# A transformer layer on one core: q's projections moved in front of the turn between attention steps, and score pieces begun at slot 12 of 48

## The chip, the cores and the metric

The kernel runs on one core of a Trainium2 chip. The metric is the device time of one execution in microseconds (us). Three runs of the kernel before gave 988.01, 996.21 and 1002.54 us; the median is 996.21 us.

## The reference, cut to what matters

One layer: token embedding with a low-rank term, layer norm, causal attention with a residual, layer norm, a quantised feed-forward block with a residual. The change touches attention alone:

```python
qkv = jnp.einsum('btc,fc->btf', x, W_qkv)        # x: 2 x 1024 x 512, 16 heads of 32
q, k, v = jnp.split(qkv, 3, axis=-1)
att = jnp.einsum('bhqd,bhkd->bhqk', q, k) / sqrt(32)
att = softmax(where(causal, att, -inf))
out = jnp.einsum('bhqk,bhkd->bhqd', att, v)
```

## The kernel before, in words

Three stages follow each other: `prepare` (weights, embedding, first layer norm), `attend` and `feed`. Each engine runs its own list of instructions in order and waits on semaphores; the lists are unrolled from common Python loops, so the place of a piece in the loop is its place on every engine.

`attend` goes over 8 halves i: four groups of four heads, two sequences each. Each half has two kinds of work, and the kernel does one kind for half i (`now`) while it does the other for half i + 1 (`ahead`).

- Attention of `now`: 12 steps, each of a block of 128 keys against up to 512 queries (4 steps for the first 512 queries, 8 for the second). A step has 4 slots, so a half has 48 slots. In slots 0 and 1 of a step PE makes transposed scores for two heads each (L961, `scoresT`), DVE masks those on the diagonal (L1101), and ACT takes the exponential (L1012, `probs`). In slot 2 PE multiplies the step before it by v (L923, `values`), and POOL adds its probabilities into a running sum (L860). Sums over keys are the denominators (L935 on PE, a copy by ACT at L1032, four reciprocals on DVE at L1095). Those of the second 512 queries are made after the turn to the next half, at its slot 0, ahead of everything else in that slot.
- Preparation of `ahead`, in pieces, each of which fills one of three PSUM banks (`work`, `NB = 3`), used in turn: projections k, q, v, two pieces each of 12 matmuls of 512 columns (L884), copied out by ACT (L979, L989) and, for k and q, split into a high and a low part by DVE (L1047); two pieces `vt` that turn v (L897); in every second half four pieces `w` that turn the next group's weights (L891, ACT L982, DVE L1052); 48 pieces `s`, score blocks whose row maximum DVE takes (L906, then L1062 or L1067); and two pieces `m` that turn the maxima (L910), behind a short DVE chain (L1074, L1077, L1080). A DMA then puts the maxima into `q_stack`, for which the first scoresT of the next half waits.

Between the split of k and q and the first `s` piece stand DMAs that copy the parts into `k_stack` and `q_stack` (L760): 4 on SP's queue and 8 on POOL's for k, then 12 on SP's for q. PE waits for all of them at `s` piece 0. ACT waits for k's copies before it writes v over k's buffer.

The two pieces in `FIRST` are prepared before slot 0 (before the turn's denominators). The others stand at the slots of a table, behind that slot's attention work: `Q_SLOTS`, `V_SLOTS` (v, v, vt, vt), w from the slot after the last of `V_SLOTS`, and s from `FIRST_SCORES` on, spread evenly up to slot 45. The pieces m stand at slot 47. Half 0 is prepared with no attention beside it, and half 7 runs with no preparation beside it. The `feed` weights are loaded over `xT` from the last `vt` group on (L782), behind the wait for v's last projection.

## Time and profile before

| what | before |
|---|---|
| median of 3 runs | 996.21 us |
| the profiled execution's own time | 988.3 us |
| its span in the profile | 986.5 us |
| mean granted TensorE clock | 0.919 |
| attention with preparation beside it (7 halves) | 216 to 674 us of the span |
| half 7 alone | 674 to 733 us |

The page's busy shares are means over three stages with different limits. The rows below come from the middle stage. Windows are given in us from the span's start; a window's row says how much of it each engine was busy. PE's busy time contains matmuls whose start overlaps the end of the one before.

### The profile page before, as it was taken

What the parts mean: (1) busy time and instruction counts of PE and PEld (TensorE: products, weight loads), DVE (VectorE), ACT (ScalarE), POOL (GpSimd) and SP (SyncE); (2) the same over time, 40 slices, a digit from 0 to 9 for tenths busy, and PEclk for the clock granted to TensorE, in tenths of its full rate; (3) what the DMA queues carried; (4) which work ended last, traced back from release to release, by engine and by line L of the source; (5) the groups of instructions that cost most, each with busy time, mean ns of one, the idle gap of its engine ahead of it and who ended that gap; (6) DMA issues with size and microseconds to landing.
All of it is one profiled execution on the core that took longest, in us unless ns stands there. A gap on an engine that the chain in (4) does not pass through costs nothing. (4 is left out here: it accounts for less than half of the span.)

```text
span 986.5 us, 11463 instructions
## 1 busy us (share of the span) xinstructions
PE 751.1 (76%) x3670; PEld 429.8 (44%) x3685; DVE 682.1 (69%) x1412; ACT 415.9 (42%) x613; POOL 541.4 (55%) x383
## 2 busy tenths in 40 slices
PE   2554555788889898898888898986727889888864
PEld 0222224556455465464554554643214445544431
DVE  3999994372965836738649467495213999999993
ACT  2333332105425235235153352543414677777753
POOL 3968854104746727647549385584741256555542
PEclk9999999859989789799899998997759899999996
DMA  6334452506023042050150320660004111120000
GB/s 194 86 99 142 141 171 76 128 2 160 0 58 94 11 119 54 12 131 9 30 154 12 78 63 13 168 263 8 12 27 144 43 57 52 54 65 22 23 21 33
DMA packets 43822, 74.70 MB, mean 76 GB/s; under 512 B 9453, under 2 KB 20871, under 8 KB 43639
## 3 DMA queue, kind: packets, MB, share of 16 engines
q1 hardware_dynamic: 38375, 59.85, 20.5%
q0 software_dynamic: 5392, 14.16, 5.7%
q8 instruction: 29, 0.48, 0.2%
q14 instruction: 26, 0.21, 0.1%
HBM read 31.63 MB, written 16.92 MB: 49 GB/s over the span
## 5 line engine op out<-in xcount | busy, mean ns | idle before, releaser
L860 POOL TENSOR_TENSOR attn_probs<-attn_probs 128x2048 f32<-128x2048 f32 (+3 forms) x80 | 259.6, 3244 | 128.4 <-ACT attn_probs L1012 73.6
L1012 ACT ACTIVATE attn_probs<-attn_scoresT 128x1024 f32<-128x1024 f32 (+1 forms) x192 | 149.6, 811 | 194.6 <-DVE attn_scoresT L1101 139.7
L906 PE MATMUL attn_work<-attn_k_stack,attn_q_stack 96*128 96x512 f32 (+3 forms) x384 | 143.9, 441 | 29.2 <-DVE attn_part_max L1062 13.0
L884 PE MATMUL attn_work<-xT,attn_w 128*128 128x512 f32 x576 | 150.8, 417 | 1.3 <-DVE attn_w L1052 1.3
L1062 DVE CUSTOM_DVE_ANT_0 attn_work<-attn_work,attn_mask_keys 128x128 f32<-128x128 f32 (+3 forms) x256 | 122.0, 499 | 26.5 <-PE attn_work L906 26.1
L884 PEld LDWEIGHTS attn_work<-xT,attn_w 128*128 128x128 f32 x576 | 115.1, 203 | 34.9 <-issue 9.8
L906 PEld LDWEIGHTS attn_work<-attn_k_stack,attn_q_stack 96*128 96x128 f32 x384 | 77.3, 207 | 119.6 <-DVE attn_part_max L1062 47.8
L961 PE MATMUL attn_scoresT<-attn_q_stack,attn_k_stack 98*128 98x512 f32 (+3 forms) x384 | 107.6, 374 | 20.7 <-ACT attn_probs L1012 19.8
L1453 PE MATMUL feed_gu<-xT,feed_xT 128*128 128x352 bf16 x512 | 84.1, 319 | 24.9 <-DVE feed_gu_sb L1357 24.9
L1101 DVE TENSOR_TENSOR attn_scoresT<-attn_scoresT,attn_mask_queries 128x256 f32<-128x256 f32 x128 | 54.2, 434 | 65.3 <-PE attn_scoresT L961 65.2
L923 PE MATMUL attn_outT<-attn_probs,attn_v 128*32 128x512 f32 (+3 forms) x768 | 91.3, 552 | 5.8 <-ACT attn_out_copy L1025 3.3
L1067 DVE TENSOR_REDUCE attn_part_max<-attn_work 128x1 f32<-128x512 f32 x128 | 86.8, 678 | 12.4 <-PE attn_work L906 12.0
L961 PEld LDWEIGHTS attn_scoresT<-attn_q_stack,attn_k_stack 98*128 98x128 f32 x384 | 67.4, 199 | 53.1 <-ACT attn_probs L1012 34.1
L1047 DVE TENSOR_TENSOR attn_qk<-attn_work,attn_qk 128x512 fp32r<-128x512 f32 x32 | 22.1, 691 | 84.4 <-ACT attn_qk L979 84.4
L1095 DVE RECIPROCAL attn_rdenom<-attn_rdenom 128x128 f32<-128x128 f32 x64 | 57.0, 925 | 25.5 <-ACT attn_rdenom L1032 25.5
L1453 PEld LDWEIGHTS feed_gu<-xT,feed_xT 128*128 128x128 bf16 x512 | 48.8, 99 | 58.3 <-DVE feed_gu_sb L1357 32.8
L531 PE MATMUL prep_lora<-prep_lb,prep_lrowT 16*128 16x512 f32 x32 | 33.1, 1136 | 47.2 <-ACT prep_lrowT L486 47.2
L838 POOL TENSOR_TENSOR attn_go<-onesf 128x1 f32<-128x1 f32 x8 | 1.5, 192 | 113.9 <-DVE attn_qk L1047 113.9
L1442 PE MATMUL feed_proj<-feed_woT,feed_attn_in 128*128 128x512 f32 x128 | 58.7, 601 | 1.6 <-DVE feed_h L1372 0.9
L1357 DVE SCALAR_TENSOR_TENSOR feed_gu_sb<-feed_gu,feed_x_scale,xT 128x1408 f32<-128x1408 f32 x32 | 53.7, 1677 | 4.8 <-PE feed_gu L1453 4.8
L979 ACT ACTIVATE attn_qk<-attn_work 128x512 fp32r<-128x512 f32 x32 | 19.1, 596 | 85.1 <-PE attn_work L884 85.1
L341 POOL TENSOR_TENSOR prep_rounded<-prep_scaled,prep_magic 128x512 bf16<-128x512 f32 (+1 forms) x26 | 40.6, 1561 | 11.8 <-DVE prep_scaled L403 11.2
(115 smaller groups left out, 1156.6 us busy)
## 6 DMA issues: line engine op xcount, KB each, us to landing
attn_q_stack<-attn_qk SPq DMA_DIRECT2D x96, 128.0 KB, 2.5
attn_k_stack<-attn_qk POOLq DMA_DIRECT2D x64, 128.0 KB, 4.7
h_scratch<-prep_hid SPq DMA_DIRECT2D x16, 256.0 KB, 2.1
attn_k_stack<-attn_qk SPq DMA_DIRECT2D x32, 128.0 KB, 3.9
attnT_scratch<-attn_attnT SPq DMA_DIRECT2D x16, 256.0 KB, 2.6
feed_attn_in<-attnT_scratch SPq DMA_DIRECT2D x16, 256.0 KB, 2.8
feed_h_in<-h_scratch SPq DMA_DIRECT2D x16, 256.0 KB, 3.1
out_dram<-feed_y SPq DMA_DIRECT2D x16, 256.0 KB, 2.0
```

Of the source, the lines that this page charges most:

```text
L860: pool.tensor_tensor(sums_at(s), sums_at(s), probs[:, PROBS_SLOT[s], :, 0:nq], ALU.add).then_inc(probs_added, 1)
L884: mm = pe.matmul(bank[:, :], w[:, y, wp, kc, :], xT[:, xp, kc, b * S + c * C:b * S + (c + 1) * C], start=(m == 0 and kc == 0), stop=(m == ...
L906: mm = pe.matmul(bank[:, 0:nk], q_stack[b][0:3 * HD, h, t * P:(t + 1) * P], k_stack[b][0:3 * HD, h, k0:k0 + nk], start=True, stop=True)
L923: mm = pe.matmul(outT[h * HD:(h + 1) * HD, q0 - c * C:q0 - c * C + nq], v[b][:, j, h * HD:(h + 1) * HD], probs[:, PROBS_SLOT[s], h, 0:nq], ...
L961: mm = pe.matmul(scoresT[hp][:, h2, 0:nq], k_stack[b][0:3 * HD + 2, h, j * P:(j + 1) * P], q_stack[b][0:3 * HD + 2, h, q0:q0 + nq], start= ...
L1012: act.activation(probs[:, PROBS_SLOT[s], hp * 2:hp * 2 + 2, 0:nq], scoresT[hp][:, :, 0:nq], ACT.Exp, scale=SM_SCALE).then_inc(probs_made, 1)
L1062: dve.tensor_tensor_reduce(out=work[u][:, 0:nk], in0=work[u][:, 0:nk], in1=mask_keys[:, C - nk:C], scale=-1.0, scalar=3.0e38, op0=ALU.add, ...
L1067: dve.tensor_reduce(part_max[:, k0 // C, h, t:t + 1], work[u][:, 0:nk], AX_X, ALU.max, negate=True).then_inc(work_free[u], 1)
L1095: dve.reciprocal(rdenom[:, cols], rdenom[:, cols]).then_inc(rdenom_made, 1)
L1101: dve.tensor_tensor(block, block, mask_queries[:, :].unsqueeze(1).to_broadcast([P, 2, P]), ALU.add).then_inc(scoresT_masked, 1)
L1442: mm = pe.matmul(proj[:, :], attn_in[:, u, k, :], woT[:, k, :], start=(k == 0), stop=(k == KC - 1))
L1453: mm = pe.matmul(gu[:, k, 0:GC], xT[:, m % 2, kc, :], wguT[:, kc, begin:begin + GC], start=(kc == 0), stop=(kc == KC - 1))
```

## The change

The pieces of q join `FIRST`; v and vt move from slots 6, 9, 12, 14 to 16, 23, 30, 34, and w with them from 15 to 18 to 35 to 38; the s pieces start at slot 12 in place of 19 and still end at slot 45. The number and the shape of all instructions stay as they are.

```diff
     STACKED = [("q", (0, 1, 2)), ("k", (0,)), ("k", (1, 2))]
     RQ = 4
-    Q_SLOTS = [0, 1]
-    V_SLOTS = [6, 9, 12, 14]
-    FIRST_SCORES = 19
+    V_SLOTS = [16, 23, 30, 34]
+    FIRST_SCORES = 12
...
-    FIRST = MAKE_V[:NC]
+    FIRST = MAKE_V[:2 * NC]
...
-        for slot, piece in zip(Q_SLOTS + V_SLOTS, MAKE_V[NC:]):
+        for slot, piece in zip(V_SLOTS, MAKE_V[2 * NC:]):
             at[slot].append(piece)
```

On PE at the turn into half 3 (work is projections and score pieces, scoresT the attention's own scores), before:

```order
L910 MATMUL attn_work<-identf,attn_neg_max_parts 32x128 x2
L923 MATMUL attn_outT<-attn_probs,attn_v 32x128 x4
L884 MATMUL attn_work<-xT,attn_w 128x512 x24
L935 MATMUL attn_work<-attn_probs,onesf 32x512 x4
L961 MATMUL attn_scoresT<-attn_q_stack,attn_k_stack 128x512 x2
L884 MATMUL attn_work<-xT,attn_w 128x512 x12
L961 MATMUL attn_scoresT<-attn_q_stack,attn_k_stack 128x512 x2
L884 MATMUL attn_work<-xT,attn_w 128x512 x12
L961 MATMUL attn_scoresT<-attn_q_stack,attn_k_stack 128x384 x4
L923 MATMUL attn_outT<-attn_probs,attn_v 32x512 x4
L884 MATMUL attn_work<-xT,attn_w 128x512 x12
L961 MATMUL attn_scoresT<-attn_q_stack,attn_k_stack 128x256 x4
```

The same place on PE in the changed kernel (its line numbers are lower by one):

```order
L909 MATMUL attn_work<-identf,attn_neg_max_parts 32x128 x2
L922 MATMUL attn_outT<-attn_probs,attn_v 32x128 x4
L883 MATMUL attn_work<-xT,attn_w 128x512 x48
L934 MATMUL attn_work<-attn_probs,onesf 32x512 x4
L960 MATMUL attn_scoresT<-attn_q_stack,attn_k_stack 128x512 x4
L960 MATMUL attn_scoresT<-attn_q_stack,attn_k_stack 128x384 x4
L922 MATMUL attn_outT<-attn_probs,attn_v 32x512 x4
L960 MATMUL attn_scoresT<-attn_q_stack,attn_k_stack 128x256 x4
L922 MATMUL attn_outT<-attn_probs,attn_v 32x384 x4
L960 MATMUL attn_scoresT<-attn_q_stack,attn_k_stack 128x128 x2
L905 MATMUL attn_work<-attn_k_stack,attn_q_stack 128x128
L905 MATMUL attn_work<-attn_k_stack,attn_q_stack 128x256
```

All four k and q pieces now stand ahead of the denominators, and between the denominators and the first score piece PE has attention's matmuls alone.

On DVE at the same turn, before (L1047 splits k and q, L1101 masks):

```order
L1087 COPY attn_max_rows<-attn_work 32x128 x2
L1047 TENSOR_TENSOR attn_qk<-attn_work,attn_qk 128x512 x2
L1095 RECIPROCAL attn_rdenom<-attn_rdenom 128x128 x4
L1101 TENSOR_TENSOR attn_scoresT<-attn_scoresT,attn_mask_queries 128x2x128
L1047 TENSOR_TENSOR attn_qk<-attn_work,attn_qk 128x512
L1101 TENSOR_TENSOR attn_scoresT<-attn_scoresT,attn_mask_queries 128x2x128
L1047 TENSOR_TENSOR attn_qk<-attn_work,attn_qk 128x512
L1101 TENSOR_TENSOR attn_scoresT<-attn_scoresT,attn_mask_queries 128x2x128 x6
```

And changed:

```order
L1086 COPY attn_max_rows<-attn_work 32x128 x2
L1046 TENSOR_TENSOR attn_qk<-attn_work,attn_qk 128x512 x4
L1094 RECIPROCAL attn_rdenom<-attn_rdenom 128x128 x4
L1100 TENSOR_TENSOR attn_scoresT<-attn_scoresT,attn_mask_queries 128x2x128 x7
L1061 ISA attn_work,attn_part_max<-attn_work,attn_mask_keys 128x128
```

The four reciprocals still stand ahead of the first mask.

On PE in slots 22 to 25 of the changed kernel, where v's second piece now stands:

```order
L922 MATMUL attn_outT<-attn_probs,attn_v 32x512 x4
L905 MATMUL attn_work<-attn_k_stack,attn_q_stack 128x512
L934 MATMUL attn_work<-attn_probs,onesf 32x512 x4
L883 MATMUL attn_work<-xT,attn_w 128x512 x12
L905 MATMUL attn_work<-attn_k_stack,attn_q_stack 128x512
L960 MATMUL attn_scoresT<-attn_q_stack,attn_k_stack 128x512 x2
L905 MATMUL attn_work<-attn_k_stack,attn_q_stack 128x128
```

The 12 matmuls of v stand between two score pieces, which before no projection did.

## Rows read from the trace of the kernel before

**Rows 1.** The page, section 1: busy us (share of the span) x instructions.

```profile
PE 751.1 (76%) x3670; PEld 429.8 (44%) x3685; DVE 682.1 (69%) x1412; ACT 415.9 (42%) x613; POOL 541.4 (55%) x383
```

**Rows 2.** Windows, halves 1 to 4: length, busy PE, PEld, DVE, ACT, POOL, clock, DMA.

```profile
281.52:347.14 65.62, 58.79 (x295) 35.03 (x291) 41.32 (x113) 25.02 (x36) 38.98 (x21) 0.89 0.23 57
347.14:417.55 70.41, 61.87 (x307) 37.26 (x303) 43.80 (x117) 26.65 (x40) 38.98 (x21) 0.89 0.25 64
417.55:480.59 63.04, 55.43 (x295) 33.35 (x291) 41.22 (x113) 25.02 (x36) 38.99 (x21) 0.96 0.24 60
480.59:546.99 66.40, 57.63 (x307) 35.30 (x303) 43.21 (x117) 26.55 (x40) 39.02 (x21) 0.96 0.26 68
```

**Rows 3.** Windows within half 3: up to the first score piece, score pieces, tail.

```profile
424.50:445.60 21.10, 19.96 (x117) 13.56 (x116) 8.42 (x15) 10.30 (x17) 12.36 (x13) 1.00 0.67 162
445.60:476.45 30.85, 27.42 (x145) 14.04 (x140) 28.76 (x89) 13.14 (x17) 24.66 (x8) 1.00 0.03 10
476.45:480.59 4.14, 1.10 (x11) 0.41 (x11) 3.35 (x9) 0.38 (x1) 1.96 (x2) 0.72 0.00 0
```

**Rows 4.** Timeline of PE, half 3: start, us, instruction [idle before <-releaser].

```profile
416.62 0.41 PE L910 MATMUL attn_work<-identf,attn_neg_max_parts 128*32 128x128 f32 x2 [3.07 <-DVE attn_neg_max_parts L1080]
...
417.55 7.03 PE L884 MATMUL attn_work<-xT,attn_w 128*128 128x512 f32 x24
...
426.07 2.91 PE L884 MATMUL attn_work<-xT,attn_w 128*128 128x512 f32 x12
...
433.70 0.62 PE L961 MATMUL attn_scoresT<-attn_q_stack,attn_k_stack 98*128 98x384 f32 x2 [1.14 <-ACT attn_probs L1012]
...
438.58 2.91 PE L884 MATMUL attn_work<-xT,attn_w 128*128 128x512 f32 x12
```

**Rows 5.** Timelines of DVE, SP, PE: q's last split, its copies, first score pieces (halves 0, 4).

```profile
177.13 0.69 DVE L1047 TENSOR_TENSOR attn_qk<-attn_work,attn_qk 128x512 fp32r<-128x512 f32 x1 [2.03 <-ACT attn_qk L979]
...
177.91 8.19 SPq L760 DMA_DIRECT2D attn_q_stack<-attn_qk  x12
...
189.25 2.40 PE L906 MATMUL attn_work<-attn_k_stack,attn_q_stack 96*128 96x128 f32 x6 [4.41 <-issue]
...
445.64 0.49 PE L906 MATMUL attn_work<-attn_k_stack,attn_q_stack 96*128 96x128 f32 x2
```

**Rows 6.** Timeline of PE, half 7: denominators at the turn, steps 1 and 3.

```profile
673.91 1.93 PE L935 MATMUL attn_work<-attn_probs,onesf 128*32 128x512 f32 x8
...
681.36 1.92 PE L961 MATMUL attn_scoresT<-attn_q_stack,attn_k_stack 98*128 98x384 f32 x4 [3.35 <-ACT attn_probs L1012]
...
687.13 0.83 PE L961 MATMUL attn_scoresT<-attn_q_stack,attn_k_stack 98*128 98x128 f32 x4
```

**Rows 7.** Window of the same stretch of half 7.

```profile
673.97:688.00 14.03, 9.73 (x48) 3.85 (x44) 6.15 (x12) 5.84 (x8) 2.73 (x1) 0.67 0.01 2
```

**Rows 8.** Timeline of PE, half 3, among the score pieces.

```profile
446.60 0.57 PE L906 MATMUL attn_work<-attn_k_stack,attn_q_stack 96*128 96x384 f32 x2
447.01 0.66 PE L961 MATMUL attn_scoresT<-attn_q_stack,attn_k_stack 98*128 98x512 f32 x2
447.51 0.46 PE L906 MATMUL attn_work<-attn_k_stack,attn_q_stack 96*128 96x512 f32 x2
...
453.02 1.06 PE L923 MATMUL attn_outT<-attn_probs,attn_v 128*32 128x512 f32 x8
454.01 0.39 PE L906 MATMUL attn_work<-attn_k_stack,attn_q_stack 96*128 96x256 f32 x1
```

**Rows 9.** Groups of DVE instructions, 417 to 481 us: count, busy us, mean ns, idle.

```profile
L1095 DVE RECIPROCAL attn_rdenom<-attn_rdenom 128x128 f32<-128x128 f32 x8 | 7.2, 927 | 0.3 <-ACT attn_rdenom L1032 0.3
L1101 DVE TENSOR_TENSOR attn_scoresT<-attn_scoresT,attn_mask_queries 128x256 f32<-128x256 f32 x16 | 6.8, 436 | 6.6 <-PE attn_scoresT L961 6.6
```

**Rows 10.** SP's timeline and a window: the loads for the feed stage.

```profile
636.58 0.44 SPq L782 DMA_DIRECT2D xT<-wguT_scratch  x1
...
655.00:660.00 5.00, 3.83 (x20) 1.81 (x19) 4.83 (x18) 1.94 (x2) 2.89 (x2) 1.00 0.48 184
```

**Rows 11.** Window of half 0's score pieces, before any attention.

```profile
190.00:215.00 25.00, 22.92 (x47) 12.73 (x45) 24.23 (x80) 0.00 (x0) 0.00 (x0) 0.50 0.00 0
```

## The prediction

> **What bounds the kernel now.** I read the page's busy shares first: PE leads with 751 us of 986 [rows 1], but that is a mean over three stages, so the next view is the windows of single halves of attention, where alone the change acts. A half runs from k's first projection matmul to the next half's. Halves with the w pieces take 70.4 and 66.4 us, those without 65.6 and 63.0 [rows 2]. In the 63.04 us of half 3, PE is busy 55.4, DVE 41.2, POOL 39.0 and ACT 25.0. PE is the nearest bound, yet 7.6 us of it are idle. Half 3 in its parts says where. Call T the time since the first k matmul, at 417.55. Up to the first score piece at T = 28.1 [rows 4, 5] PE is nearly full: 1.1 us idle of 21.1 behind k's pieces [rows 3]. From there to T = 58.9 DVE is the limit: busy 28.8 of 30.9 us, while PE idles 3.4 us. In the tail PE waits 3.1 us for the chain that ends in neg_max_parts [rows 4]. So the half is PE-bound, then DVE-bound, and the change mixes the two parts: score pieces earlier, v's projections among them.
>
> **The change part by part: the top.** k's 24 matmuls take 7.0 us [rows 4], q's 2 x 2.9. The denominators so start at T = 12.8 in place of 7.0. Behind them come DVE's four reciprocals, then the first mask, the exponential, and only then PE's scores of step 1. Before, q's pieces lay under that chain, and the trace leaves 1.1 us of it bare [rows 3, 4]. That cover is gone. What the bare chain costs is seen in half 7, which has no preparation beside it: from denominators to the scores of step 1 it takes 7.45 us, to those of step 3 (slot 12) 13.2 us [rows 6]. That puts slot 12 at T = 26.0 at the latest; half 7 ran its matmuls at a granted clock of 0.67 [rows 7], between the levels 1.2 and 2.4 GHz, and at the upper level I estimate 2 to 3 us less. A second wait ends at about the same time. q_stack's 12 copies can start after q's last split. In half 0, where k and q also come back to back, piece 0 started 11.4 us after that split's end (189.25 - 177.82) [rows 5]. The split now ends at T = 14.3 (12.8 and 1.5 us for ACT's copy and DVE's split), so piece 0 comes at T = 25.7. I take that value: it does not depend on the clock. Score pieces thus start 2.4 us earlier than now, not the 7 slots that the table suggests. In these 12.9 us PE has 5.1 us of work: denominators 1.0, three steps of scores 2.3, two of values 1.8 (a values step of full width takes 0.99, a pair of scores 0.50 [rows 8]). So 7.8 us are idle, 6.7 more than now.
>
> **The score stretch.** What has moved in: v 2 x 2.9, vt about 0.8, the rest of steps 3 and 4. A score piece costs PE 0.2 us (two in 0.41) [rows 8]; I use 0.22. On DVE, 28.8 us busy less four reciprocals (3.6) and six masks (2.6) [rows 3, 9] leave 22.5, so 0.47 a piece. By sections:
> - Slots 12 to 22: 16 pieces 3.5, v 2.9, scores 2.3, values 1.9: PE 10.6. DVE has 8.3. PE sets 10.6.
> - Slots 23 to 34: denominators 1.0, v 2.9, values 3.0, scores 3.0, vt 0.8, 17 pieces 3.7: PE 14.4. DVE has 17 x 0.47, four reciprocals and two masks: 12.4. But while PE is at denominators and v, 3.9 us, no score piece comes, and the three banks hold only 3 x 0.47 = 1.4 us of DVE work. DVE then stands still for 2.5: 14.9.
> - Slots 35 to 46: PE 7.2; DVE 15 x 0.47 and six masks: 9.7. DVE sets 9.7.
>
> The sum is 35.2, so slot 46 ends at T = 60.9 against 58.9: +2.0 a half, and the tail's DVE chain stays as it is, since DVE is again behind. Seven halves: **+14 us**. The ends for one half: -1.0, if PE alone counted (32.2 us from T = 25.7), and +4, if also the first v piece stops DVE (2.5 us more, of which PE's slack in that section takes a part).
>
> **Smaller terms.** The w pieces cost 3.4 us a half now (66.4 against 63.0). At slots 35 to 38 their ACT copy stands behind the exponentials of step 9 and their DVE split ahead of score pieces, in the section that DVE sets. Three halves, 0 to 2 us each: **+3**. Half 0: 25 us of score pieces, DVE busy 24.2 at a granted clock of 0.50, 1.2 GHz [rows 11]. v's pieces lay under the wait for q_stack before; now each stops DVE for its 2.9 us (5.8 at the lower clock) less 1.4: 3 to 9, **+5**. The feed loads start at 636.6, T = 26, and are through by about 657.5 [rows 10], 21 us. From slot 30, T = 47 by the sections, they end at T = 68, when SP has the maxima's copy for half 7 to send at 64; half 7 has no k or q to cover a late copy. 0 to 5, **+1.5**. SP's other DMAs keep their order, and POOL, with 39 us of adds and the like in 63, begins them late by the same few us but closes the 2 us holes it has: 0, hidden under PE; if that fails the exponentials of steps 9 to 11 are late.
>
> **The clock.** Behind the tail's idle time the clock falls: 0.72 in the tail window [rows 3], and k's matmuls take 0.29 us each where q's take 0.24 [rows 4]. The new idle time at the top is like the stretch of half 7 at 0.67 [rows 7]; a similar 1.2 us a half is the upper end, 0 the lower. I take **+5** in all. Against that, halves 1 and 2 are 2.6 and 4.0 us longer than halves 3 and 4 at a mean clock of 0.89 against 0.96 [rows 2]; denser PE work may take half of it away: **-3**.
>
> The Trainium skill, "TensorE: Matmul & The Clock Gate", HAM oscillation, has the same rule, that idle gaps of PE bring its clock down. By it the full clock term would come in every half, +8 in place of +5; the sum would be 3 us higher.
>
> **Sum.** 14 + 3 + 5 + 1.5 + 5 - 3 = 25.5. Against the profiled execution, 988.3 us (span 986.5), that is 1014. That execution is the fast end of the three; the median is 7.9 us above it, and I add the same: **1021 us**, 2.5% more. A difference under 2%, 20 us, I count as no change.
>
> **The rivals.**
> - *The score stretch takes it all back* (no change). DVE is fed at every moment but v's, so PE's idle 3.4 us and the roughly 3 us by which DVE's pace stretches score pieces go: -1 to +0.5 a half, with the small terms +3 to +12 in all: about 1002. For it: PE's load is only 55 of 63 us. Against: the sections do not mix, 9.7 us of DVE work remain behind the last v. Chance 0.31.
> - *Faster.* The one mechanism is that DVE never runs dry: three banks suffice if PE's order lets score pieces queue up before v, and DVE comes to slot 47 with no backlog. Then the half ends at T = 57.9, the tail's wait of 3.1 us shrinks by some 1.5, and the slow clock of halves 1 and 2 goes. 7 x -2.5 - 6.6 + 8 = -16, or -24 without the terms of half 0: 972 to 980. It decides when DVE's backlog at v exceeds 2.9 us; the three banks hold 1.4, which speaks against. The Trainium skill, "Perfetto Trace Analysis", Optimization Strategy, says that interleaving regimes with different limits may improve performance; that is this rival. Chance 0.07.
> - *The clock stays low into the score stretch.* v's first piece and the steps around it at 1.2 GHz cost up to 4 us a half: +28 on top of 20, 1044. For it: half 7's 0.67 [rows 7] and the slow clock of halves 1 and 2. Against: 12.8 us of dense projections just before. Chance 0.10.
>
> My forecast has 0.52, with its own range 1008 to 1035.
>
> **How the numbers follow.** The forecast and the clock rival lie mostly above 1016: slower 0.5. The tie and the lower third of the forecast: same 0.43. Faster 0.07. The range that leaves out most of the faster rival and the worst of the clock: 988 to 1040. It takes in -1.0 a half with no clock term below, and +4 a half above.
>
> **What would show it.** After, a half without w should have 48 projection matmuls in one run of about 12.8 us; PE idle of 6 to 8 us between denominators and the first score piece, put down to ACT's probs and to q_stack's copies; score piece 0 at T = 25 to 26; DVE idle of 2 to 3 us at the second v piece; and the tail's wait still near 3 us. Halves should be 65 us, not 63. The prediction is wrong if q_stack's copies land sooner, if DVE has no hole at v, or if the clock's mean over a half moves by more than 0.04.

## The result, and the profile after

The changed kernel takes 1057.3 us (median of 4 runs, 1048.6 to 1064.2) against 997.8 us for the kernel before in runs beside it: a ratio of 1.0605, 95% interval 1.0488 to 1.0723. Measured once more, beside other runs of the kernel before, it came out at 1053.95 against 994.33, ratio 1.062 [1.0546, 1.0693]. It is slower by some 60 us, where the forecast was 25 and the range ended at 1040. The profiled execution has a span of 1058.7 us at a mean granted clock of 0.879; before it was 986.5 us at 0.919. That profiled execution before is the fastest of its kernel's four (988.0 against the median of 997.8), so the spans differ by 72 us where the medians differ by 60.

Busy times after, from the page's first part (as [rows 1]):

```profile
PE 784.9 (74%) x3685; PEld 445.5 (42%) x3685; DVE 693.0 (65%) x1412; ACT 420.6 (40%) x613; POOL 541.3 (51%) x383
```

Beside [rows 1] this splits the growth of the span, 72.2 us. PE does the same instructions and is busy 33.8 us longer with them (the trace before lacks the records of 15 matmuls behind attention, about 1 us). The other 38.4 us are PE standing still. This is bookkeeping and not yet a cause: PE can also work slowly where something else sets the pace. ACT and POOL have hardly changed.

Where it is: the m pieces (the end of each preparation) start at 226.08, 305.24, 374.81, 452.47, 521.91, 601.26, 673.31 and 745.16 us, against 215.88, 280.42, 346.04, 416.62, 479.49, 546.13, 609.06 and 672.97. So half 0's preparation ends 10.2 us later, but its q copies are already sent 2.9 us later (180.81 against 177.91 [rows 5]), ahead of anything that the change moves; 7.3 us are its own. Halves 0, 2 and 4, which carry the w pieces, are longer by 14.6, 7.1 and 12.7 us; halves 1, 3, 5 and 6 by 4.0, 6.6, 9.1 and 7.9. From the last m piece to the end it is 313 us in both.

The windows of halves 1, 3, 4 and 5 after, with the columns of [rows 2]:

```profile
306.33:375.91 69.58, 58.69 (x295) 34.68 (x291) 43.07 (x113) 25.67 (x36) 39.03 (x21) 0.89 0.23 54
453.57:523.01 69.44, 58.37 (x295) 34.51 (x291) 43.27 (x113) 25.48 (x36) 39.01 (x21) 0.89 0.23 54
523.01:602.36 79.35, 66.50 (x306) 39.43 (x303) 44.51 (x117) 27.43 (x40) 38.91 (x21) 0.80 0.22 57
602.36:674.41 72.05, 61.26 (x295) 36.54 (x291) 43.20 (x113) 25.69 (x36) 38.98 (x21) 0.83 0.22 52
```

Half 3 went from 63.0 to 69.4 us: PE busy 55.4 to 58.4, idle 7.6 to 11.1, clock 0.96 to 0.89. Half 4, with w, went from 66.4 to 79.4: busy 57.6 to 66.5, idle 8.8 to 12.9, clock 0.96 to 0.80. In half 4 PE's longer busy time is two thirds of the growth.

Half 3 after in its three parts (as [rows 3]): up to the first score piece, the score pieces, the tail.

```profile
453.57:479.54 25.97, 21.58 (x91) 13.99 (x87) 8.53 (x14) 8.23 (x12) 6.33 (x10) 0.78 0.55 123
479.54:517.30 37.76, 35.60 (x196) 20.11 (x195) 29.82 (x91) 16.59 (x22) 28.64 (x10) 1.00 0.04 15
517.30:523.01 5.71, 1.19 (x15) 0.41 (x11) 4.92 (x9) 0.66 (x2) 4.04 (x3) 0.71 0.00 0
```

The first score piece comes at T = 26.0. The score stretch takes 37.8 us, in which PE is busy 35.6 and DVE 29.8 at a full clock. Before, DVE was busy 28.8 of 30.9. Over the whole stretch PE is now the busier engine, but not in every part of it. Cut at the prediction's slots (12 to 22, 23 to 34, 35 to 46), the stretch is:

```profile
479.54:491.34 11.80, 11.24 (x64) 6.60 (x63) 8.03 (x28) 5.62 (x8) 6.38 (x5) 1.00 0.07 24
491.34:508.08 16.74, 15.67 (x82) 8.65 (x82) 12.84 (x34) 7.37 (x9) 13.47 (x3) 1.00 0.00 0
508.08:517.30 9.22, 8.70 (x52) 4.85 (x51) 8.95 (x29) 3.59 (x6) 8.79 (x3) 1.00 0.09 31
```

In the first part PE sets the pace, in the last DVE does. The middle part holds DVE's longest stop; from that stop's end at 495.63 us to the end of the stretch DVE is busy 21.0 of 21.7 us. The tail is 5.7 us, before 4.1.

The timeline of PE in half 3 after (start, us, instruction, idle before):

```profile
453.57 13.34 PE L883 MATMUL attn_work<-xT,attn_w 128*128 128x512 f32 x48
466.84 1.06 PE L934 MATMUL attn_work<-attn_probs,onesf 128*32 128x512 f32 x8
467.83 1.20 PE L960 MATMUL attn_scoresT<-attn_q_stack,attn_k_stack 98*128 98x512 f32 x4
473.42 1.92 PE L960 MATMUL attn_scoresT<-attn_q_stack,attn_k_stack 98*128 98x384 f32 x4 [4.39 <-ACT attn_probs L1011]
475.27 1.94 PE L922 MATMUL attn_outT<-attn_probs,attn_v 128*32 128x512 f32 x8
477.14 1.22 PE L960 MATMUL attn_scoresT<-attn_q_stack,attn_k_stack 98*128 98x256 f32 x4
478.29 1.03 PE L922 MATMUL attn_outT<-attn_probs,attn_v 128*32 128x384 f32 x8
479.26 0.44 PE L960 MATMUL attn_scoresT<-attn_q_stack,attn_k_stack 98*128 98x128 f32 x2
479.54 0.44 PE L905 MATMUL attn_work<-attn_k_stack,attn_q_stack 96*128 96x128 f32 x2
...
482.39 2.97 PE L883 MATMUL attn_work<-xT,attn_w 128*128 128x512 f32 x12
...
492.34 3.02 PE L883 MATMUL attn_work<-xT,attn_w 128*128 128x512 f32 x12
...
498.07 1.00 PE L905 MATMUL attn_work<-attn_k_stack,attn_q_stack 96*128 96x512 f32 x3
498.91 0.63 PE L960 MATMUL attn_scoresT<-attn_q_stack,attn_k_stack 98*128 98x512 f32 x2
...
521.91 0.58 PE L909 MATMUL attn_work<-identf,attn_neg_max_parts 128*32 128x128 f32 x2 [4.52 <-DVE attn_neg_max_parts L1079]
```

All projections of k and q stand in one run; the bare chain costs one wait of 4.4 us; the score pieces start right behind slot 12's scores with no wait of their own. Three score pieces (of 512, 384 and 512 columns) take 0.84 us from their start to the next row's (498.07 to 498.91), 0.28 each. Summed in this way, and without PE's waits, the 48 pieces of the stretch hold PE for 14.3 us, 0.30 each. In the kernel before the same sum is 14.1.

DVE in the same half, the three places where it waits over 1 us among the score pieces, and the end of its chain:

```profile
485.63 0.69 DVE L1066 TENSOR_REDUCE attn_part_max<-attn_work 128x1 f32<-128x512 f32 x1 [2.52 <-PE attn_work L905]
...
491.45 0.70 DVE L1061 CUSTOM_DVE_ANT_0 attn_work<-attn_work,attn_mask_keys 128x512 f32<-128x512 f32 x1 [1.13 <-PE attn_work L905]
...
495.63 0.69 DVE L1066 TENSOR_REDUCE attn_part_max<-attn_work 128x1 f32<-128x512 f32 x1 [3.42 <-PE attn_work L905]
...
518.73 1.48 DVE L1073 TENSOR_TENSOR attn_neg_max<-attn_part_max 128x32 f32<-128x32 f32 x1
520.24 1.29 DVE L1076 CAST attn_neg_max_parts<-attn_neg_max 128x32 fp32r<-128x32 f32 x1
521.57 0.19 DVE L1079 TENSOR_TENSOR attn_neg_max_parts<-attn_neg_max,attn_neg_max_parts 128x32 f32<-128x32 f32 x1
```

Both v pieces stop DVE. Ahead of the second stop PE is at the denominators and v for 3.85 us (491.34 to 495.19), and DVE is idle for 3.42 of them: the banks held about 0.4 us of work for it. Over all seven halves DVE's wait for score pieces at its reduce (16 of a half's 48 pieces) grew from 12.0 to 52.0 us (groups by line; the last column is the idle time ahead of them and its releaser), after:

```profile
L1066 DVE TENSOR_REDUCE attn_part_max<-attn_work 128x1 f32<-128x512 f32 x112 | 76.5, 683 | 52.7 <-PE attn_work L905 52.0
```

and before:

```profile
L1067 DVE TENSOR_REDUCE attn_part_max<-attn_work 128x1 f32<-128x512 f32 x112 | 75.8, 677 | 12.1 <-PE attn_work L906 12.0
```

### The profile page after: what moved, and what is told of

Read it like the earlier page. It is cut to its first block and busy times, and to the rows that moved or that the text cites. A ratio compares the mean times of both kernels' runs of the same rounds, so it can differ in the third digit from the quotient of the medians.

```text
span 1058.7 us, 11478 instructions
## 1 busy us (share of the span) xinstructions
PE 784.9 (74%) x3685; PEld 445.5 (42%) x3685; DVE 693.0 (65%) x1412; ACT 420.6 (40%) x613; POOL 541.3 (51%) x383
## 5 line engine op out<-in xcount | busy, mean ns | idle before, releaser
L859 POOL TENSOR_TENSOR attn_probs<-attn_probs 128x2048 f32<-128x2048 f32 (+3 forms) x80 | 259.4, 3242 | 190.9 <-PE attn_outT L922 143.8
L905 PE MATMUL attn_work<-attn_k_stack,attn_q_stack 96*128 96x512 f32 (+3 forms) x384 | 150.7, 441 | 43.7 <-DMA attn_q_stack<-attn_qk 20.5
L883 PE MATMUL attn_work<-xT,attn_w 128*128 128x512 f32 x576 | 159.5, 439 | 1.5 <-DVE attn_w L1051 1.3
L960 PE MATMUL attn_scoresT<-attn_q_stack,attn_k_stack 98*128 98x512 f32 (+3 forms) x384 | 117.8, 409 | 41.0 <-ACT attn_probs L1011 40.1
L883 PEld LDWEIGHTS attn_work<-xT,attn_w 128*128 128x128 f32 x576 | 124.0, 218 | 39.0 <-issue 9.8
L960 PEld LDWEIGHTS attn_scoresT<-attn_q_stack,attn_k_stack 98*128 98x128 f32 x384 | 76.3, 227 | 90.2 <-ACT attn_probs L1011 74.9
L922 PE MATMUL attn_outT<-attn_probs,attn_v 128*32 128x512 f32 (+3 forms) x768 | 100.3, 602 | 5.0 <-ACT attn_out_copy L1024 2.5
L1100 DVE TENSOR_TENSOR attn_scoresT<-attn_scoresT,attn_mask_queries 128x256 f32<-128x256 f32 x128 | 55.4, 439 | 55.4 <-PE attn_scoresT L960 55.3
L1094 DVE RECIPROCAL attn_rdenom<-attn_rdenom 128x128 f32<-128x128 f32 x64 | 57.0, 926 | 25.5 <-ACT attn_rdenom L1031 25.5
L1452 PEld LDWEIGHTS feed_gu<-xT,feed_xT 128*128 128x128 bf16 x512 | 48.8, 99 | 58.4 <-DVE feed_gu_sb L1356 33.0
L1481 PE MATMUL feed_down<-xT,feed_tT 128*128 128x512 bf16 x176 | 44.8, 407 | 5.4 <-ACT feed_tT L1298 5.4
```

The source lines that it names most:

```text
L859: pool.tensor_tensor(sums_at(s), sums_at(s), probs[:, PROBS_SLOT[s], :, 0:nq], ALU.add).then_inc(probs_added, 1)
L883: mm = pe.matmul(bank[:, :], w[:, y, wp, kc, :], xT[:, xp, kc, b * S + c * C:b * S + (c + 1) * C], start=(m == 0 and kc == 0), stop=(m == ...
L905: mm = pe.matmul(bank[:, 0:nk], q_stack[b][0:3 * HD, h, t * P:(t + 1) * P], k_stack[b][0:3 * HD, h, k0:k0 + nk], start=True, stop=True)
L922: mm = pe.matmul(outT[h * HD:(h + 1) * HD, q0 - c * C:q0 - c * C + nq], v[b][:, j, h * HD:(h + 1) * HD], probs[:, PROBS_SLOT[s], h, 0:nq], ...
L960: mm = pe.matmul(scoresT[hp][:, h2, 0:nq], k_stack[b][0:3 * HD + 2, h, j * P:(j + 1) * P], q_stack[b][0:3 * HD + 2, h, q0:q0 + nq], start= ...
L1094: dve.reciprocal(rdenom[:, cols], rdenom[:, cols]).then_inc(rdenom_made, 1)
```

## The experiments

Each ratio is to the kernel before, run beside it on the same chip. Diffs start from the changed kernel unless it is said that they start from the kernel before; `...` stands for lines left out.

### Which of the two moves costs

**q alone in front**: q stays in `FIRST`, v and the score pieces go back to where they were in the kernel before.

```diff
-    V_SLOTS = [16, 23, 30, 34]
-    FIRST_SCORES = 12
+    V_SLOTS = [6, 9, 12, 14]
+    FIRST_SCORES = 19
```

> The kernel before with one part of the change: q's pieces in FIRST. v, vt, w and the score pieces stay at slots 6 to 14, 15 to 18 and from 19. Theory GAP (the loss comes from the turn, where PE has nothing to put under the bare chain reciprocals, mask, exponential): v at slot 6 cannot start before step 1 is through, about 20 us after k's first matmul, so the first score piece comes at 32 us in place of 28, +4 us a half, 7 halves: about 1025 us. Theory AMONG (the loss comes from v's pieces standing between score pieces, which leave DVE without work): nothing of it is here, so at most +7 us: 998 to 1005 us.

Measured 1029.35 us, ratio 1.0361 [1.0312, 1.041]. The wait for the first exponential stands in full here too:

```profile
354.90 12.63 PE L883 MATMUL attn_work<-xT,attn_w 128*128 128x512 f32 x48
...
374.05 1.92 PE L960 MATMUL attn_scoresT<-attn_q_stack,attn_k_stack 98*128 98x384 f32 x4 [4.39 <-ACT attn_probs L1011]
```

Moving q alone costs 36 us, near the 1025 us of GAP: 3.2 us a half more wait (4.39 against 1.14 [rows 3, 4]), the rest slower or later work behind it. In the halves without w the first score piece comes at T = 33.6 to 34.8, and the score stretch is as long as before.

**q back, the rest moved** (diff from the kernel before).

```diff
-    V_SLOTS = [6, 9, 12, 14]
-    FIRST_SCORES = 19
+    V_SLOTS = [16, 23, 30, 34]
+    FIRST_SCORES = 12
```

> The other part of the change alone: v, vt at slots 16, 23, 30, 34, w at 35 to 38, score pieces from slot 12, but q's pieces at slots 0 and 1 as before. GAP: the turn is as before, so about as before, 990 to 1005 us. AMONG: the score stretch is that of the changed kernel, 38 us and a tail of 5.7 us in a half without w, and starts at 28 us, when q_stack's copies land: 71 to 72 us a half, 1045 to 1065 us.

Measured 1070.36, ratio 1.0734 [1.0697, 1.0771]. This is above AMONG's range. With q at slots 0 and 1 the score pieces come at T = 27.1, 1.0 us earlier than before. PE stands idle for 5.9 us ahead of them, for q_stack's copies, since v no longer fills that time. The granted clock is 0.50 in the 4.5 us that follow and 0.66 at v's first piece, which takes 4.19 us in place of 2.97. So this kernel's loss of 73 us holds a wait besides v among the score pieces, and the two moves do not add up (36 and 73 us against 60 together).

**v in the gap** (v's pieces back in the part without score pieces; w goes with them to slots 12 to 15).

```diff
-    V_SLOTS = [16, 23, 30, 34]
+    V_SLOTS = [2, 6, 9, 11]
```

> q's pieces in front and score pieces from slot 12 as changed, but v and vt at slots 2, 6, 9, 11, under the bare chain of the turn and ahead of the score pieces, w at 12 to 15. AMONG: score pieces start at 26 us as in the changed kernel and take 31 us with a tail of 4 us as before, 61 us a half in place of 63: about 985 us. GAP: the chain at the turn still costs, halves of 67 us or more: above 1020 us.

Measured 1015.93, ratio 1.019 [1.0135, 1.0244]: between the two theories. The half from 429.98 us:

```profile
429.98:459.78 29.80, 27.57 (x122) 19.24 (x119) 8.43 (x14) 9.69 (x15) 9.62 (x12) 0.86 0.50 116
459.78:491.54 31.76, 29.41 (x165) 14.89 (x163) 29.57 (x91) 15.08 (x19) 24.94 (x8) 1.00 0.03 10
491.54:497.49 5.95, 1.20 (x14) 0.41 (x10) 5.16 (x9) 0.66 (x2) 4.50 (x3) 0.61 0.00 0
```

The stretch is back to 31.8 us and near DVE's pace. The top is 3.8 us longer than after, since v now fills it and more, and the tail is as long as after, where AMONG had 4 us. Moving only v's four pieces (and w behind them) gives back 41 of the 60 us, so v's pieces among the score pieces are the larger part of the loss.

### The score stretch

**v's matmuls cut to a third** (each v piece makes only the first of its three terms, 4 matmuls in place of 12).

```diff
-                terms = [(0, 0), (0, 1), (1, 0)]
+                terms = [(0, 0), (0, 1), (1, 0)] if kind != "v" else [(0, 0)]
...
```

> The changed kernel with v's pieces cut to 4 of their 12 matmuls (the low parts' terms of v are left out). Theory AMONG, in the form RING (a projection between score pieces stops DVE for its own length less the 1.4 us of work that three banks hold): v now takes 1.0 us, less than 1.4, so DVE's holes of 2.5 and 3.4 us behind the two v pieces vanish, and a half loses 4 to 6 us: 1015 to 1030 us. Rival (DVE stands because the bank of v is held by ACT's copy behind the exponentials): holes of 1.5 us and more stay, and a half loses 2 us or less: 1043 us or more.

Measured 1034.09, ratio 1.0402 [1.0368, 1.0435]. DVE's waits of over 0.6 us around the two v pieces (470.27 and 480.20 us) are:

```profile
471.69 0.69 DVE L1066 TENSOR_REDUCE attn_part_max<-attn_work 128x1 f32<-128x512 f32 x1 [0.70 <-PE attn_work L905]
...
474.47 0.69 DVE L1066 TENSOR_REDUCE attn_part_max<-attn_work 128x1 f32<-128x512 f32 x1 [1.69 <-PE attn_work L905]
...
479.31 0.70 DVE L1061 CUSTOM_DVE_ANT_0 attn_work<-attn_work,attn_mask_keys 128x512 f32<-128x512 f32 x1 [1.12 <-PE attn_work L905]
...
481.67 0.69 DVE L1066 TENSOR_REDUCE attn_part_max<-attn_work 128x1 f32<-128x512 f32 x1 [1.60 <-PE attn_work L905]
```

The pieces are 1.8 us shorter (1.15 and 1.20 against 2.97 and 3.02 us), and the holes behind them go from 2.52 to 0.70 and from 3.42 to 1.60: each shrinks by v's shortening and does not vanish. The wait of 1.69 is another: there PE waited 1.70 us for ACT's copy of v out of its bank, which is the rival's mechanism, at one place of a half. A ring with 1.4 us of work in it would have hidden the first v piece, of 1.15 us, altogether, and left 0.6 us of the second hole (denominators and v, 2.0 us). It holds only 0.3 to 0.4 us: DVE takes each piece nearly as it comes. So the form RING failed, and the time lies between its range and the rival's. The 20 us (by the ratios) that this kernel gains lie near the 25 us (14 x 1.8) by which PE's work in the stretch shrank.

### The halves with w

**w at slots 24 to 27.**

```diff
-                at[V_SLOTS[-1] + 1 + n].append(piece)
+                at[24 + n].append(piece)
```

> The changed kernel with its four w pieces at slots 24 to 27 in place of 35 to 38. Halves with w were 7 to 15 us longer than before the change, those without 4 to 9. Theory W-LATE (at slots 35 to 38 w's split on DVE waits for ACT behind the exponentials of step 9, in a section that DVE sets): the three halves lose 5 to 8 us each, 1057 - 20 = 1037 us. Rival (it is the load of the next weights between k's and q's copies, and the clock): no change beyond 5 us.

Measured 1050.36, ratio 1.0557 [1.0522, 1.0592]; its halves with w are 77.8, 75.9 and 76.9 us. They were 79.2, 77.7 and 79.4, so the place of w is worth 1.4 to 2.5 us a half; W-LATE asked for 5 to 8.

**The 768 KB load of the next weights behind q's copies** on SP's queue, where before it stood between k's and q's.

```diff
                 stack(sp, b, "qk".index(kind))
+            if kind == "q" and c == NC - 1 and b == 1:
+                if not isinstance(g, int) or g < G - 1:
+                    load_w(g + 1)
...
-            if kind == "q" and c == 0 and b == 1:
-                if not isinstance(g, int) or g < G - 1:
-                    load_w(g + 1)
```

> The changed kernel with the 768 KB load of the next group's weights issued behind q's 12 copies in place of ahead of them. Theory QUEUE (between k's and q's copies the load shares 16 DMA engines that are at a share of 0.9 and more, and puts off the first score piece from 26.0 to 28.6 us in the three halves that have it): 2.6 us less in each of three halves, about 1049 us. Rival (the load is not what those halves lose): 1057 us within 3.

Measured 1041.9, ratio 1.0488 [1.0453, 1.0524]. Its w halves are 73.5, 73.6 and 74.9 us, against 78.7 on the mean for the changed kernel, and two of the four others came out 3 us shorter, too; the gain of 12 us (by the ratios) is above QUEUE's 8. In the changed kernel the w halves' first score piece comes at T = 28.3 to 29.0, in the others at 25.6 to 26.3; with the late load it is 24.9 to 25.9 in the w halves. SP's timeline of half 4 in the changed kernel, and PE's wait for q_stack's copies behind it:

```profile
531.84 3.37 SPq L759 DMA_DIRECT2D attn_k_stack<-attn_qk  x4
535.25 0.59 SPq L768 DMA_DIRECT2D w_rows<-in_L_attn_W_qkv_dram  x1
537.27 8.71 SPq L759 DMA_DIRECT2D attn_q_stack<-attn_qk  x12
...
551.58 0.77 PE L905 MATMUL attn_work<-attn_k_stack,attn_q_stack 96*128 96x128 f32 x2 [3.13 <-issue]
```

The last of these copies landed at 551.49 us, 28.5 us after k's first matmul. Before, the same load stood at the same place in the queue and q's copies landed at T = 28.6 in half 4, but v's and w's matmuls filled the time: PE's idle time just ahead of the first score piece was 0.2 us there.

**w's copy and split cut to one column a row**, in the changed kernel and in the kernel before.

```diff
-                act.activation(w[:, :, 0, c, :], work[u][:, 0:3 * P].rearrange("p (y c) -> p y c", c=P),
+                few = P if isinstance(i, int) and i < 0 else 1
+                act.activation(w[:, :, 0, c, 0:few], work[u][:, 0:3 * P].rearrange("p (y c) -> p y c", c=P)[:, :, 0:few],
```

and the same in DVE's subtraction.

> The changed kernel, with ACT's copy and DVE's split of each w piece inside attention cut to one column of each row (the next groups' weights stay those of the first; matmuls, pieces, load and waits stay). Theory PIECES: what makes the halves with w pieces 6 to 10 us longer than the others (77.7 to 79.4 against 69.4 to 72.1) is the work of these pieces on ACT and DVE in the section that DVE sets, with PE waiting behind it: three halves shorter by 4 us or more each, 1045 or below. Rival LOAD: it is the 768 KB load and the later q_stack copies behind it, with the low clock that follows; then only the removed busy time itself can go, under 1.5 us a half, 1053 to 1060.

Measured 1047.02, ratio 1.0546 [1.0463, 1.063], beside the changed kernel once more:

> The changed kernel once more, as the base for the single edits of this call: 1050 to 1062 us. If it comes out at 1050 or below, the guard of the adds alone (1050.67) has bought nothing at all.

at 1053.95. The 7 us between them lie between the two expectations, nearer to PIECES. In the profiled executions the w halves shrank from 78.2, 78.6 and 79.2 us to 74.8, 75.2 and 75.5, 3.5 each, where PIECES asked for 4 or more and LOAD for under 1.5; the others stayed within 0.2.

> The same cut of w's copy and split in the kernel before. There the w pieces stand at slots 15 to 18, in the part that PE sets. PIECES gives under 1 us a half (996 against 998); if the three halves lose 2 us or more each, DVE and ACT set the pace there too: 990 or below.

Measured 987.3, ratio 0.9956 [0.9916, 0.9997]: 7 us here as well by the medians, 4 by the ratio, where the second of the two outcomes asked for 990 or below. The profiled execution is the slowest of its ten (996.88), and its w halves are 69.0, 64.4 and 68.7 us, no shorter on the mean than the kernel before's 67.2, so where those 4 to 7 us lie I cannot say. The excess of the w halves over the others in the changed kernel is 8.6 us (3.4 before): 3.5 are w's work on ACT and DVE, 3.4 the load (the excess that the late load removes), and 1.7 are left, if the two add. The granted clock is part of all of these: in the changed kernel's three w halves PE was busy 37 us of the score stretches at the lower clock, in the other four 15.

### The tail

**POOL's adds of the last two steps cut to one column** (the sums of those steps are incomplete).

```diff
-                pool.tensor_tensor(sums_at(s), sums_at(s), probs[:, PROBS_SLOT[s], :, 0:nq], ALU.add
+                few = 1 if s >= NS - 2 else nq
+                pool.tensor_tensor(sums_at(s)[:, :, 0:few], sums_at(s)[:, :, 0:few],
+                                   probs[:, PROBS_SLOT[s], :, 0:few], ALU.add
...
```

> The changed kernel with POOL's adds of steps 10 and 11 cut to one column of each head (the denominators then lack the rest). Theory PORT (DVE's small chain at the tail is held up while POOL works: 3.0 to 3.3 us in place of 1.6, its 128x32 operations taking 1.2 to 1.9 us each): the chain takes 0.5 to 1 us, the wait before the pieces m falls by 1.5 to 2.5 us a half, 8 halves: about 1042 us. Rival BACKLOG (the tail is long since DVE comes late to it): the chain's operations keep their lengths, 1057 us within 4.

Measured 1042.28, ratio 1.0497 [1.0458, 1.0535]. PE's wait for the chain fell from 26.2 to 15.4 us in all (22.6 in the kernel before), 1.4 a half. The chain's three instructions take 0.19, 0.18 and 0.19 us in every half.

**The adds behind the chain** (step 11's in the kernel before, as in this diff; steps 10 and 11 in the changed kernel, with `s >= 10`).

```diff
                 pool.wait_ge(probs_made, i * 2 * NS + 2 * s + 2)
+                if s >= 11 and i + 1 < 2 * G:
+                    pool.wait_ge(neg_max_made, (i + 1) * 3 + 3)
```

> The kernel before, with one wait added: POOL starts the add of step 11 only when DVE's chain for the maxima of the next half is through. The trace shows that chain's first operation at 1.05 us a time where it takes 0.19 with POOL idle. Theory PORT: 0.9 us less in each of 7 halves and some clock, 985 to 991 us against 995 of the kernel before, 0.5 to 1% faster. Rival (the add only moves, and the exponential or the denominators then wait for it): same within 0.3% or slower.

Measured 987.33, ratio 0.9956 [0.9929, 0.9983]: a little faster than the kernel before, inside PORT's range. PE's wait for the chain is 15.4 us in all, before 22.6. In DVE's timeline the chain is:

```profile
481.68 0.19 DVE L1076 TENSOR_TENSOR attn_neg_max<-attn_part_max 128x32 f32<-128x32 f32 x1
481.90 0.18 DVE L1079 CAST attn_neg_max_parts<-attn_neg_max 128x32 fp32r<-128x32 f32 x1
482.12 0.19 DVE L1082 TENSOR_TENSOR attn_neg_max_parts<-attn_neg_max,attn_neg_max_parts 128x32 f32<-128x32 f32 x1
```

> The changed kernel with the same wait for POOL's adds of steps 10 and 11, the computation whole. Theory PORT: as small_adds, which cut those adds, 1042 us within 4. Rival (in small_adds it was the missing POOL work that gave the time, not the free DVE chain): 1052 us or more.

Measured 1050.67, ratio 1.0589 [1.0547, 1.0631]. PE's wait for the chain is 13.0 us in all, half of what it was, but the time is only 3 us under the changed kernel's 1053.95, within its runs' spread, and between the two outcomes named. The trace shows where a part of the gain goes. The last m piece starts at 730.40 us, 12 to 15 us earlier than in the changed kernel's two profiled executions (742.22 and 745.16). From there to the end it is 319.1 us in place of 313.5: at the turn into half 7 no projections stand ahead of the denominators, and they wait for the adds that the guard put off.

```profile
734.25 1.94 PE L936 MATMUL attn_work<-attn_probs,onesf 128*32 128x512 f32 x8 [2.69 <-POOL attn_probs L861]
```

The rest of those 5.6 us lies in the first matmuls of `feed`.

**The best of the v-in-gap order**: v at 2, 6, 9, 11, the late load and the guard together.

> The change with its three losses taken away: v and vt at slots 2, 6, 9, 11 as in v_in_gap, the weights' load behind q's copies, and POOL's adds of steps 10 and 11 behind the chain. Theory (the three losses are separate): v_in_gap's 1016 us less about 10 for the load less 12 to 18 for the chain (2.8 us a half there, which become 0.6): 988 to 996 us, within 1% of the kernel before. Rival (they overlap, and the turn's bare chain with its slow clock stays): 1000 to 1010 us.

Measured 1002.35, ratio 1.0108 [1.0077, 1.0138]. That is in the rival's range: the three losses overlap. Here too it is 319.4 us from the last m piece to the end. Even without those 6 us, an estimate of 996 against 992, q in front would not be faster than the kernel before.

### The clock

**Filler matmuls in the gap** (three added pieces at slots 1, 7 and 10: 12, 4 and 4 matmuls, results thrown away).

```diff
+        for n, slot in enumerate([1, 7, 10]):
+            at[slot].append(("x", n))
...
```

> The changed kernel with filler matmuls in the turn's gap: a piece of 12 at slot 1 and pieces of 4 at slots 7 and 10, whose results nobody reads (DVE copies one column of each). PE's own work grows by about 4.8 us a half. Theory CLOCK (the gap brings the granted clock down to 1.2 GHz, and v's first piece and the attention steps around it then cost 2 to 4 us a half): the mean clock rises above 0.90 and the time falls to 1035 to 1050 us. Rival (the gap costs by its length alone): clock as it was or no shorter time, 1057 us or up to 15 us more.

Measured 1054.36, ratio 1.0617 [1.0577, 1.0658]. The mean clock rose from 0.879 to 0.909, the time stayed, as the rival had it. Its half 4, the one in which the changed kernel's clock was lowest:

```profile
520.95:597.55 76.60, 66.36 (x326) 40.19 (x322) 44.48 (x120) 27.46 (x40) 39.01 (x21) 0.90 0.23 59
```

PE is busy 66.4 us as in the changed kernel, 5.9 of them with the 20 fillers: the other matmuls take 60.5 in place of 66.5. The clock gives back 6 us of PE's time in that half, and the fillers cost as much as it gives. The half is 2.8 us shorter; the mean of all seven is 73.5 us against 73.8 and 74.2 in the changed kernel's two profiled executions.

**Six filler matmuls in the tail of the guarded kernel before**, where PE waits anyway.

```diff
+                if c == 0 and i >= 1:
+                    pe.wait_ge(probs_made, (i - 1) * 2 * NS + 2 * NS - 1)
+                    for kc in range(6):
+                        pe.matmul(scoresT[0][:, 0, :], q_stack[b][0:3 * HD, 0, 0:P], k_stack[b][0:3 * HD, kc % 4, 0:C],
+                                  start=True, stop=True)
                 pe.wait_ge(neg_max_made, i * 3 + 3)
```

> The kernel before, with POOL's last add behind neg_max_parts and six added matmuls of 512 columns on PE in the tail, into a bank that is free, before the m pieces. Their results are thrown away. Theory CLOCK: the idle tail costs k's matmuls their upper clock (0.29 us against 0.24 each, 24 of them, 1.2 us a half): 8 us less than with the guard alone, 979 to 983. Rival: the clock does not follow so small a filler, or the fillers themselves delay the m pieces: 987 or more.

Measured 981.16, ratio 0.986 [0.9819, 0.99]; the guard alone had 0.9956, so by the ratios the filler is worth 9 us, by the medians 6. PE's timeline there:

```profile
348.69 1.66 PE L914 MATMUL attn_scoresT<-attn_k_stack,attn_q_stack 96*128 96x512 f32 x6
350.76 0.39 PE L917 MATMUL attn_work<-identf,attn_neg_max_parts 128*32 128x128 f32 x2 [0.41 <-DVE attn_neg_max_parts L1087]
...
351.44 5.75 PE L886 MATMUL attn_work<-xT,attn_w 128*128 128x512 f32 x24
```

and with the guard alone:

```profile
352.62 0.52 PE L912 MATMUL attn_work<-identf,attn_neg_max_parts 128*32 128x128 f32 x2 [2.09 <-DVE attn_neg_max_parts L1082]
...
353.66 6.92 PE L886 MATMUL attn_work<-xT,attn_w 128*128 128x512 f32 x24
```

k's 24 matmuls take 5.75 us in place of 6.92. So it is, within 0.03 us, in four of the seven halves; in the other three they take 6.4 to 7.0, and all seven together 42.9 us in place of 49.8. Those 6.9 us are close to what the version gains over the guard alone. It is 1.4% faster than the kernel before.

## Why the prediction was wrong

It had the direction and the first mechanism, and less than half of the size. The seven halves grew by 62 us in the profiled executions: 6.9 a half in those without w (48 in all seven), where the stretch and the clock together were to give 16, and 14 more for w, where 3 were forecast. By its own terms:

- **The top of the half: right in its time, not in its working.** Score piece 0 was put at T = 25.7 and came at 26.0; k and q at 12.8 us took 13.3. But PE was to have 5.1 us of work and 7.8 us idle in the gap. It had 8.3 us of work and 4.4 idle, at a granted clock of 0.73 (window 466.84 to 479.54). The estimate priced the gap's scores and values at their speed among dense work. The copies landed at T = 25.5, as forecast, but half 3's first score piece waited for PE's own slower chain and not for them. That both ended within half a microsecond of each other is luck.
- **The score stretch: the step that failed.** The sum took a score piece at 0.22 us of PE, from two short rows of [rows 8]. The 48 pieces of [rows 3]'s own stretch give 0.29, and 0.30 after. That mistake is 3.8 us of PE's work a half: 36 us in the stretch, not 32. Priced at 0.30, the prediction's three sections are 11.9 (PE), 15.8 (PE) and 9.7 (DVE), 37.4 us in all in place of 35.2; measured are 11.8, 16.7 and 9.2, 37.8 in all. A second term failed with it, the 1.4 us of work that three full banks were to hold for DVE at v. They held 0.4, since PE sets the pace up to there and DVE takes the pieces as they come. The prediction's own first section, set by PE, already meant that the banks are near empty at the second v piece. The third section was right: behind the second v piece DVE sets the pace. Slot 46 ended at T = 63.7 in place of 60.9, +4.8 us a half in place of +2.0, and past the upper end of +4. Cutting v's matmuls moved the time by about their length, and taking v out of the stretch gave back 41 us.
- **The tail "stays as it is": wrong by 1.6 us in half 3.** DVE's first two small instructions took 1.48 and 1.29 us where they take 0.19 and 0.18 in the kernel with the guard. Two of POOL's adds end at 520.16 and 521.50 us, and the two DVE instructions at 520.21 and 521.53 (the rows stand in the last section). Over all the halves PE's wait for the chain grew by only 3.6 us, from 22.6 to 26.2. The stretching was there before, once a half: the chain's first instruction (L1074) took 1.18 us in each of the seven halves, in the tail that the prediction took as given. The prediction itself saw that POOL begins its adds later, and costed it at nothing. Small adds and the guard both take the stretching away, so the cause is shown; its share of the final time is small and not firm (3 to 11 us).
- **The w pieces: +3 forecast, about +14 measured**, from the excess of the w halves' growth (34.4 us) over three times the other halves' 6.9. The term looked at w's place (1.4 to 2.5 us a half, as w_early shows) and not at the weights' load ahead of q's copies, which had been covered before and is bare now: PE waits 2.8 and 3.1 us ahead of the first score piece in halves 2 and 4, before 0.2. It looked also at ACT's and DVE's work, and put it at 0 to 2 us a half where cutting it gave 3.5.
- **Half 0: +5 forecast, +7.3 measured**, within its bounds of 3 to 9. The two v pieces took 4.87 and 3.02 us, 7.9 in all: hardly anything was hidden under a backlog. The first score piece came 11.4 us after q's last split, as forecast.
- **The feed loads: +1.5 forecast, nothing seen.** From the last m piece on, the two kernels need the same time.
- **The clock: moved far more than forecast; what it cost in time is only in part known.** The net term was +2. The prediction's own sign of being wrong, a half's mean clock moving by more than 0.04, came: 0.96 to 0.89 in half 3, 0.96 to 0.80 in half 4. In the seven halves PE was busy at the lower clock for 53 us before and 122 after: in k's and q's projections 25 and 25, between them and the first score piece 0 and 37, in the score stretch 22 and 52, in the tail 7 and 8. The upper clock is twice the lower, so I estimate that the added 69 us cost PE half of them, 35 us of work; its busy time in these halves grew by 30. Not all of it is time of the kernel. The 37 us in the gap are already in T = 26.0, which came as forecast, and half 3's stretch ran at 1.00 throughout. Halves 5 and 6, whose stretches did not, are 2.5 us longer than halves 1 and 3. The prediction named a clock rival (1044) and put it at 0.10, with the argument that dense projections stand ahead. They do, and the clock falls in the 12.7 us behind them; but v's first piece in half 3 ran at the upper clock (2.97 us), so the rival's own form was not seen there. In half 4 the clock is at 0.50 from 590 us to the half's end at 602.36, a place that the prediction did not consider. It fell behind PE's wait for w's split (1.29 us at 586.72); that this wait brought it down is not shown. The Trainium skill, "TensorE: Matmul & The Clock Gate", HAM oscillation, which the prediction quoted, would have put the whole clock term in every half. The trace agrees that the clock falls behind PE's idle time, and the growth of PE's busy time is far over the +8 worked out there.

The filler runs show that PE's slower work is bought back with gain only where the filler itself is free, in the tail; in the gap it cost what it gave.

What stays open: how much of the kernel's time the lower clock costs in the w halves and in halves 5 and 6, since each edit that removes a wait also moves the clock; and the last 1.7 us of a w half.

## What to carry to other kernels

Before a piece of work is moved from a part bound by one engine into a part bound by another, sum each engine's load in that part from the trace's own rows for all pieces in it. A price of 0.22 in place of 0.30 us, times 48, left 3.8 us of PE's work out of every half. A buffer ring covers a long piece only if the producer is ahead when it starts, so look for idle time of the producer on a full ring, not at the number of banks. Where the tail of a loop leaves PE idle, filler matmuls into a free bank can be worth more than the reordering: here the guard and six matmuls gave 1.4% over the kernel before, the reordering none.

## What the runs showed of the hardware

- An instruction of DVE on 128x32 elements in SBUF takes 0.18 to 0.19 us alone and 1.1 to 1.9 us under POOL's adds (in half 3 of the changed kernel 1.48 and 1.29, DVE's L1073 and L1076 against POOL's L859), ending within 0.05 us of the end of an add. The last two adds of POOL in the tail shown above:

```profile
517.82 2.34 POOL L859 TENSOR_TENSOR attn_probs<-attn_probs 128x1024 f32<-128x1024 f32 x1
520.24 1.26 POOL L859 TENSOR_TENSOR attn_probs<-attn_probs 128x512 f32<-128x512 f32 x1
```

  The Trainium skill, "SBUF — State Buffer", SBUF: two separate sides, says that VectorE and GpSimd share one pair of ports under an exclusive lock, and that a VectorE instruction in a two-port mode, or with two SBUF inputs against a GpSimd instruction that reads SBUF, waits for the whole of a GpSimd instruction that started first. The trace agrees: 1.48 us at L1073, whose two inputs are in SBUF, against 0.19 with the adds kept away. DVE's other instructions in these rows read PSUM and are not stretched.
- The copies of k and q together keep the 16 DMA engines busy at a share near 0.9 from 466.84 to 479.54 us. A 768 KB load ahead of q's 12 copies puts the first score piece 2.4 to 4.1 us later (T = 28.3 to 29.0 against 24.9 to 25.9 in the same halves with the load behind them).
- With six matmuls of 512 columns (1.66 us) in the idle tail, the 24 behind them ran at 0.24 us each in place of 0.29 in four of seven halves, and at 0.27 to 0.29 in the other three.
